# Two more batches' normalized rows turned for the gate by DVE out of DRAM, and batch 13's gate turned behind a V product

**Trace summary.** The page is one execution under the profiler, slowest core; times in us unless marked ns, Lnnn a source line. Parts: engine busy times, 40 slices in busy tenths (PEclk is TensorE's granted clock), DMA queues, the critical chain, the costliest instruction groups (busy, mean ns, idle before and its releaser), DMA issues.

```text
span 923.5 us, 18566 instructions
## 1 busy us (share of the span) xinstructions
PE 904.4 (98%) x5666; PEld 852.0 (92%) x5666; DVE 713.0 (77%) x1305; ACT 502.1 (54%) x697; POOL 286.5 (31%) x314
## 2 busy tenths in 40 slices
PE   8999999999999999999999999999999999999985
PEld 6989888888888889999999999999999999999971
DVE  6668888888877887867777777777777777777756
ACT  5354544455444467646666666666666666666521
POOL 4234545555445558731111111111111111110003
PEclk9999999999999999999999999999999999999995
DMA  7434443335422455377857888853753753751009
GB/s 240 160 120 141 154 155 116 114 133 159 141 70 70 114 138 159 94 184 210 209 166 194 241 246 251 247 163 110 194 163 110 194 163 110 195 162 49 18 16 364
DMA packets 103239, 143.96 MB, mean 156 GB/s; under 512 B 29600, under 2 KB 68256, under 8 KB 100000
## 3 DMA queue, kind: packets, MB, share of 16 engines
q1 hardware_dynamic: 95776, 126.10, 45.4%
q0 software_dynamic: 7424, 17.38, 7.4%
HBM read 111.91 MB, written 31.53 MB: 155 GB/s over the span
## 4 chain that ended last, share of the span: by engine, by line
PE 87%; DVE 5%; POOL 3%; issue 2%; DMA 2%; ACT 1%; SPq 0%; DVEq 0%; POOLq 0%; ACTq 0%
PE bank L1429 27%; PE bank L1431 27%; PE bank L1430 27%; DVE x_all L1419 2%; POOL slot_pair L672 1%; DMA xg<-xn_dram,idx 1%; DMA idx<-slot_pair 1%; PE bank L1555 1%; PE bank L1512 1%; PE bank L1557 0%; DMA wk_raw<-in_wk_t 0%; POOL xg L702 0%; PE bank L1574 0%; PE bank L1443 0%; PE bank L1463 0%
## 5 line engine op out<-in xcount | busy, mean ns | idle before, releaser
L1429 PE MATMUL bank<-h_hi,w_hi 128*128 128x352 f32 x744 | 241.4, 324 | 0.0
L1431 PE MATMUL bank<-h_hi,w_lo 128*128 128x352 f32 x744 | 240.1, 323 | 0.0
L1430 PE MATMUL bank<-h_lo,w_hi 128*128 128x352 f32 x744 | 239.0, 321 | 0.0
L702 POOL DMA_INDIRECT xg<-xn_dram,idx x72 | 88.9, 1234 | 362.1 <-DMA idx<-slot_pair 346.4
L1007 DVE TENSOR_TENSOR w_lo<-w_raw,w_hi 128x2048 fp32r<-128x2048 f32 (+1 forms) x74 | 165.9, 2242 | 27.9 <-ACT w_hi L879 18.7
L896 ACT ACTIVATE h<-bank,bias 128x352 f32<-128x352 f32 x192 | 95.8, 551 | 138.3 <-PE bank L1431 138.1
L879 ACT ACTIVATE w_hi<-w_raw 128x2048 fp32r<-128x2048 f32 x71 | 135.4, 1908 | 35.6 <-PE bank L1431 32.4
L1429 PEld LDWEIGHTS bank<-h_hi,w_hi 128*128 128x128 f32 x744 | 139.8, 188 | 0.1
L1430 PEld LDWEIGHTS bank<-h_lo,w_hi 128*128 128x128 f32 x744 | 139.7, 188 | 0.0
L1431 PEld LDWEIGHTS bank<-h_hi,w_lo 128*128 128x128 f32 x744 | 139.3, 187 | 0.0
L1007 DVE TENSOR_TENSOR h_lo<-h,h_hi 128x704 fp32r<-128x704 f32 x88 | 78.1, 888 | 79.0 <-ACT h_hi L902 79.0
(11 more groups left out here) (221 smaller groups left out, 1739.7 us busy)
## 6 DMA issues: line engine op xcount, KB each, us to landing
w_raw<-in_w SPq DMA_DIRECT2D x24, 1024.0 KB, 5.2
xq<-rows_dram SPq DMA_DIRECT2D x80, 176.0 KB
w_raw<-in_w SPq DMA_DIRECT2D x48, 256.0 KB, 6.6
rows_dram<-xg SPq DMA_DIRECT2D x20, 512.0 KB, 3.3
wb<-slot_pair SPq DMA_DIRECT2D x24, 352.0 KB, 4.7
xt_raw<-in_x_t SPq DMA_DIRECT2D x16, 512.0 KB, 3.9
c_raw<-in_ctx_t SPq DMA_DIRECT2D x16, 512.0 KB, 3.8
x_all<-in_x SPq DMA_DIRECT2D x16, 512.0 KB, 4.5
```

The lines of the kernel that those rows point to most:

```text
L702: pool.indirect_dma_start(xg[0:n, c], None, rows, bass.IndirectOffsetOnAxis(ap=idx[0:n, c, 0:1], axis=0)).then_inc(gathered, 16)
L1429: pe.matmul(out_ap, lh, rh, start=(i == 0), stop=False)
L1430: pe.matmul(out_ap, lh, rl, start=False, stop=False)
L1431: last = pe.matmul(out_ap, ll, rh, start=False, stop=(i == n - 1))
```

**Starting point.**

| what | value |
|---|---|
| time, median of 3 runs | 925.94 us (925.78 to 928.17) |
| the profiled execution: time, span | 925.24 us, 923.5 us |
| PE busy | 904.4 us (98%) |
| DVE busy | 713.0 us (77%) |
| ACT busy | 502.1 us (54%) |
| POOL busy | 286.5 us (31%) |
| PE's share of the chain that ended last | 87% |
| granted TensorE clock, mean | 0.986 |

**Task.**

```python
x = x + tanh(g_xattn[0]) * xattn(layernorm(x), ctx, Wq, Wkv)      # per batch: Q K', softmax, times V
x = x + tanh(g_ffn[0]) * ffn(layernorm(x), gate_w, gate_b, w1, b1, w2, b2, w3, b3)

# ffn, its gate:
logits = einsum('bsd,de->bse', x, gate_w) + gate_b
probs = softmax(logits, axis=1)              # over the 256 tokens of a batch
vals, idx = top_k(probs, 2)                  # two experts of eight for each token
# then three ReLU layers of 512x512 for each expert, a weighted sum over the tokens of each expert,
# and out[b, s] = the sum of the picked experts' vectors
```

**Patch.** Batches 10 and 11 also take the way over DRAM and DVE, and their gates and batch 12's run two steps behind. The step numbers at which the pipeline loops are moved with it: the loop now runs from step 3 to 12, and steps 13 and 14 stand unrolled. Behind the last step, the turning of batch 13's probabilities stands behind the first half of batch 15's V product, where it stood before it.

```diff
-BATCHES = (-1, 3, 11, B - 1)
+BATCHES = (-1, 3, 13, B - 1)
...
-GATE_BLOCKS = 10
+GATE_BLOCKS = 12
 LATE_GATE = GATE_BLOCKS + 1
...
             scores(B - 1)
+            values(B - 1, 0)
             gate_transposes(B - 3)
-            values(B - 1, 0)
             values_with_ranks(B - 1, 1, B - 3)
             pt_transposes(B - 1)
             xn2_transposes(B - 2)
```

**Estimate beforehand.** TensorE was taken to set the pace where the change acts, waiting only 2.0 us between 235 and 400 us. The sum was 925.9 - 2.0 - 0.4 + 0.1 = 923.6 us, range 922.1 to 926.0.

**After the run.** New time over old: 0.9971, so close to no change.

The changed kernel took 923.57 us (median of 8 executions, 923.03 to 924.46), the kernel before 926.19 us in the same comparison (8 executions, 924.67 to 928.17). The ratio is 0.9971, 95% interval 0.9962 to 0.9980: 2.6 us faster, between 1.9 and 3.5 us. The profiled execution took 923.53 us, with a span of 921.8 us; that of before took 925.24 us, span 923.5 us.

A forecast was written before the change was run, and what follows sets the result against it.

The forecast's parts named there:

- Sixteen transposes removed: In the steps of batches 10 and 11, eight TensorE transposes fewer each, at 0.99 us per eight: 2.0 us gained.
- The wait for the normalized rows xn2 moves to batch 12: TensorE's 0.66 us wait ahead of the first transposes probably moves to batch 12, the first TensorE turns; counted as nothing.
- DVE's two transposes cost TensorE nothing: DVE gains two transposes of 2.03 us, has idle time for them, and delays second norm statistics at next to no TensorE cost.
- Behind the loop, 0.4 us gained by earlier gathers: After step 14 loses batch 12's two-best pick, gathers start earlier, easing the 1.1 us et_lo wait: 0.4 us gained.
- Batch 13's probabilities turned behind the first half of the V product: Behind the last step, the turning waits for little and the ranks in the second half perhaps 0.1 us.
- The way to a slower kernel: GpSimd sends batch 12's pairs about 3 us later, delaying batch 14's second norm and the second gather: 927 us.
- the 0.3 us counted: Behind the steps: 0.4 us gained by earlier gathers, against 0.1 us lost to batch 13's ranks.

**Why the prediction was right, and in which parts it was not.**

The forecast was 923.6 us; 923.57 us were measured. The main cause it named is the cause: the sixteen transposes that TensorE no longer makes for batches 10 and 11. With sixteen idle transposes of a constant put back into the same two steps of the changed kernel (with its loop shortened by two steps, which by itself made no difference), the time went from 924.6 to 927.4 us, level with the kernel before at 927.25 us. TensorE's stretch from batch 11's to batch 15's scores grew by 1.75 us of that. Later turning of batch 13's probabilities alone gained nothing (927.8 us against 927.25 us).

- **Sixteen transposes removed, counted as 2.0 us.** Over-sized as a net term. TensorE's stretch from batch 11's to batch 15's scores fell from 82.66 to 81.56 us in one pair of traces and from 82.93 to 81.31 us in another: 1.1 and 1.6 us. The transposes themselves gave 1.94 us in the first pair (3.92 us for four groups, 1.98 us for two), but two things were given back. Ahead of the transposes that are left, TensorE waited 1.1 us where it had waited 0.7 us. And two more gates now run two steps behind, with their ranks (the small products that number the picked tokens) in the middle of the attention product: the four attention products took 12.14 us for 11.59 us, without the ranks. Neither term is in the sum.
- **The wait for the normalized rows xn2 moves to batch 12, counted with nothing.** Right in its place, somewhat short in size: 0.93 us there, and 0.18 us at batch 13, for 0.66 us. In the second pair it was 0.66 and 0.18 us for 0.93 us.
- **DVE's two transposes cost TensorE nothing.** TensorE shows no wait in steps 11 and 12, where it had turned these batches, and none ahead of their logits in steps 12 and 13. DVE's busy time rose by 2.9 us. The Trainium skill, "VectorE: DVE Perf Modes", section "The three transpose paths", says that DVE's transpose works on 32x32 blocks alone, which is why these rows must come back from DRAM in blocks; the trace shows it as one instruction of 2.03 us on 128x1024.
- **Behind the loop, 0.4 us gained by earlier gathers.** The mechanism was seen only in part. The stretch meant is the seam, from batch 15's scores to the turning of the fourth tile's rows. The first gather was issued 2.5 us earlier (309.00 for 311.47 us), the second only 0.8 us earlier (330.10 for 330.89 us). The wait of 1.1 us for the low part of the second tile's rows (et_lo) went, but 0.7 us for the low part of the first tile's hidden layer (h_lo) came in its place, and the seam took 70.18 us for 70.03 us. In the second pair it took 68.84 for 69.62 us. So the gain is -0.15 us in one pair and 0.8 us in the other.
- **Batch 13's probabilities turned behind the first half of the V product, a cost of 0.1 us.** They were indeed ready before it (319.80 for 320.47 us). The margin is 0.7 us. The 1.3 us that the prediction took from step 13 of the kernel before was misread: the probabilities were ready there at 280.63 us and the second V product began at 281.31 us, 0.7 us too. Where the turning was put back ahead of the product, TensorE waited 2.10 us, yet the kernel took 924.8 us for 924.6 us with the turning behind it: later waits of 1.2 us vanished. The ranks waited between 0 and 0.54 us, by execution.
- **The way to a slower kernel: GpSimd sends batch 12's pairs 3 us later and holds up the second norm.** It did not come about. The pairs were sent at 314.97 us for 315.35 us. In the kernel before they stood behind the first gather on GpSimd; that gather is now 2.5 us earlier, and GpSimd waits 2.39 us for DVE to make the pairs.

That the time came out at the forecast to within 0.1 us is in part luck, as two errors met: the steps gave 1.1 to 1.6 us and not 2.0 us, and what lies behind them gave more than the 0.3 us counted. That remainder is 0.9 to 1.5 us of the 2.5 to 2.6 us by the medians. A part of it lies in a stage that the prediction left out, the output stage: 0.8 us in the first pair and 0.4 us in the second. It took 24.2 us in all four traces without the sixteen transposes and 24.6 to 25.8 us in all four with them. In these four, and in none of the others, a block of instructions is fetched by DMA while the output is stored, and the stores take 5.1 to 6.0 us to land for 4.6 or 4.7 us. The sixteen idle transposes alone took such fetches from 19 to 20 in the whole execution. So fewer TensorE instructions, and not less TensorE time, would be the cause there; this is likely and not shown. The other part, 0.8 us of seam in the second pair and none in the first, is not settled. One candidate, argued and not shown: ScalarE's second ReLU of the first tile starts on time or up to 1.7 us after its product is done. The executions of the kernel before spread over 3.5 us (925.3 to 928.8 us in one comparison).

**What to carry to other kernels.**

Where the pace setter never waits for long, work taken off it is worth most of its own time, even if another engine does twice as much for it: here 1.94 us of transposes gave 1.1 to 1.6 us in the steps, for two DVE transposes of 2.03 us each. Subtract what the new arrangement splits: each insertion into a stream of products costs a change-over (here 0.24 us for ranks between two halves of an attention product, 3.02 for 2.78 us), and a wait that belongs to a chain on other engines moves to the next place that needs it. And to test such a sum, put the work back with nobody reading it: that prices it apart from everything else that the change moved. Then read stage by stage where the price falls. Here 1.75 us fell in the steps, and 1.5 us in the output stage, 600 us later, where a transfer of instructions came back with the work.

**What the runs showed of the hardware.**

- The same 128x2 power on GpSimd took 0.72 us in most steps and 1.80 us where DVE had begun a subtraction of two 128x1024 operands 0.01 us before it. In the second trace of the changed kernel it began 0.03 us ahead of DVE's subtraction and took 0.72 us; the 128x2 product behind it then took 1.02 us, as in most steps, where it takes 0.20 us when no such DVE operation runs. The power or the product is lengthened, by 1.1 or 0.8 us of the chain to xn2, and TensorE waited 0.93 or 0.66 us for it. The Trainium skill, "SBUF — State Buffer", section "SBUF: two separate sides", says that GpSimd and a DVE operation with two SBUF inputs take turns at a shared pair of ports, each holding it for a whole instruction, and that whoever starts first goes first. By that rule the delay falls on a GpSimd instruction that begins second, and the trace agrees. By the same rule DVE's subtraction would be held back where the power began first; there the trace does not show it, as the subtraction took 1.24 us for 1.22 us.
- Storing the same 8.39 MB of output took 24.2 us from the first output product to the end in four traces, and 24.6 to 25.8 us in four others, in which one transfer of instructions (0.02 MB) fell among the stores.
- Executions of one unchanged program differed by 3.5 us, more than the change is worth, with the stretch behind the steps taking from 68.84 to 72.33 us over eight traces of six kernels. A single pair of traces would have given 0.9 us or 2.4 us on TensorE for the same change.
